# Moving the small norm arithmetic of the linear stage from GpSimd to VectorE

## The diff under test

The small number is added by DVE instead of POOL, right behind the moments. POOL raises the sum to the power -0.5 and does nothing else for the norms of this stage. DVE then makes the shift as one instruction, mean times -1 times `rstd`, in place of POOL's product and subtraction. DVE's instruction for the shift of the layer norm stands behind the second add of the pair in the same body, and that for the routing behind the products of the next body. Both norms of the stage are changed, in the class of each; the two classes get the same three functions, apart from one semaphore's name.

```diff
+    def vector_epsilon(self, dve, b):
+        dve.wait_ge(self.moments_done, b + 1)
+        at_least(dve, self.rstd_done, b)
+        dve.tensor_scalar(self.shifted[:, :], self.moments[:, :, 1], EPS, None, ALU.add).then_inc(self.shifted_done, 1)
+
+    def gpsimd_power(self, pool, b):
+        pool.wait_ge(self.shifted_done, b + 1)
+        at_least(pool, self.rows_done, b)
+        pool.tensor_tensor(self.rstd[:, :], self.shifted[:, :], self.power[:, :], ALU.pow).then_inc(self.rstd_done, 1)
+
+    def vector_shift(self, dve, b):
+        dve.wait_ge(self.rstd_done, b + 1)
+        at_least(dve, self.rows_done, b)
+        dve.scalar_tensor_tensor(self.shift[:, :], self.moments[:, :, 0], -1.0, self.rstd[:, :], ALU.mult, ALU.mult)\
+            .then_inc(self.shift_done, 1)
...
@@ -1594,6 +1626,7 @@
             def moments(b):
                 at_least(dve, norm.shift_done, b)
                 norm.vector_moments(dve, b)
+                norm.vector_epsilon(dve, b)
 
             def products(b, n):
 
@@ -1660,6 +1693,8 @@
                 choose(t - 3, 17)
                 if valid(t + 1):
                     products(t + 1, 1)
+                if valid(t - 1):
+                    route.vector_shift(dve, t - 1)
                 choose(t - 3, 18)
                 if valid(t + 1):
                     add_twos(t + 1)
@@ -1684,6 +1719,8 @@
                 choose(t - 2, 12)
                 if valid(t + 5):
                     combine(t + 5, 1)
+                if valid(t + 4):
+                    norm.vector_shift(dve, t + 4)
                 choose(t - 2, 13, 14)
                 if valid(t + 5):
                     statistics(t + 5)
@@ -1703,15 +1740,11 @@
                     dve.wait_ge(x_done, t + 1)
                     route.vector_statistics(dve, t)
                     route.vector_moments(dve, t)
+                    route.vector_epsilon(dve, t)
             route.vector_tables(dve)
 
         @block.gpsimd
         def _(pool):
-            def shift(b):
-                at_least(pool, norm.rows_done, b)
-                norm.gpsimd_rstd(pool, b)
-                norm.gpsimd_shift(pool, b)
-
             norm.gpsimd_setup(pool)
             pool.memset(norm.zero[:, :], 0.0).then_inc(norm.power_set, 1)
             pool.wait_ge(norm.power_set, 2)
@@ -1727,9 +1760,9 @@
                 if valid(t - 4):
                     route.gpsimd_scatter(pool, t - 4, (2, 3))
                 if valid(t + 4):
-                    shift(t + 4)
+                    norm.gpsimd_power(pool, t + 4)
                 if valid(t):
-                    route.gpsimd_shift(pool, t)
+                    route.gpsimd_power(pool, t)
                 if valid(t - 3):
                     route.gpsimd_scatter(pool, t - 3, (0, 1))
```

More of the change, by code:

```diff
@@ L500, in gpsimd_setup, with vector_epsilon, gpsimd_power, vector_shift @@
         pool.wait_ge(self.consts_set, 1)
+    def vector_epsilon(self, dve, b):
+        dve.wait_ge(self.moments_done, b + 1)
+        at_least(dve, self.rstd_done, b)
+        dve.tensor_scalar(self.shifted[:, :], self.moments[:, :, 1], EPS, None, ALU.add).then_inc(self.eps_added, 1)
+    def gpsimd_power(self, pool, b):
+        pool.wait_ge(self.eps_added, b + 1)
+        at_least(pool, self.rows_done, b)
+        pool.tensor_tensor(self.rstd[:, :], self.shifted[:, :], self.power[:, :], ALU.pow).then_inc(self.rstd_done, 1)
+    def vector_shift(self, dve, b):
+        dve.wait_ge(self.rstd_done, b + 1)
+        at_least(dve, self.rows_done, b)
+        dve.scalar_tensor_tensor(self.shift[:, :], self.moments[:, :, 0], -1.0, self.rstd[:, :], ALU.mult, ALU.mult)\
+            .then_inc(self.shift_done, 1)
     def gpsimd_shift(self, pool, b):
```

## The program it belongs to

```python
def _layernorm(x, axis=-1, eps=1e-05):
    m = jnp.mean(x, axis=axis, keepdims=True)
    v = jnp.var(x, axis=axis, keepdims=True)
    return (x - m) / jnp.sqrt(v + eps)
...
    x = x + _L0_attn_a_ref(_layernorm(x, axis=-1), ...)
    x = x + _L0_ffn_ref(_layernorm(x, axis=-1), ...)
    x = x + _L0_attn_b_ref(_layernorm(x, axis=-1), ...)   # linear attention
    x = x + _L0_ffn_ref(_layernorm(x, axis=-1), ...)      # two of eight experts for each token
```

## Where the time went without the edit

| | |
|---|---|
| time, median of 3 runs | 1398.45 us (1394.78 to 1400.02) |
| the profiled execution | 1400.9 us |
| its span | 1399.1 us |
| busy in the span: PE, DVE, ACT, POOL | 1141.5, 864.7, 758.2, 705.5 us |
| idle of ACT ahead of the routed rows in 910 to 1130 us, put down to POOL | 40.4 us |
| idle of POOL ahead of the route's first add in 910 to 1130 us, put down to DVE | 23.8 us |

### Profiler output for the unedited kernel

How to read it: one execution, slowest core, us unless ns; L and a number is a source line. 1 busy time by engine, 2 the same in 40 slices (tenths; PEclk the granted TensorE clock), 3 DMA queues, 4 the chain that set the end, 5 groups by cost and what they waited for, 6 DMA issues and landing times. The chain is left out here.

```text
span 1399.1 us, 22779 instructions
## 1 busy us (share of the span) xinstructions
PE 1141.5 (82%) x5932; PEld 697.0 (50%) x5932; DVE 864.7 (62%) x2517; ACT 758.2 (54%) x1712; POOL 705.5 (50%) x897
## 2 busy tenths in 40 slices
PE   1889988898989888891899995699888732999895
PEld 0433333333333333331788884466566522877774
DVE  1677777888777877724343442799877850344444
ACT  1177767777767676661455552465455411554442
POOL 3211133343333353334477776226878773776665
PEclk9999989999989989885899998799989955999998
DMA  4325254233323332201677773302211123788886
GB/s 154 62 49 118 48 110 81 64 64 63 65 61 63 64 75 59 43 22 62 193 226 226 225 225 101 116 31 75 64 34 39 40 78 95 223 247 279 258 273 186
DMA packets 106319, 159.51 MB, mean 114 GB/s; under 512 B 23557, under 2 KB 54938, under 8 KB 106192
## 3 DMA queue, kind: packets, MB, share of 16 engines
q1 hardware_dynamic: 86608, 119.74, 33.5%
q0 software_dynamic: 17280, 34.13, 7.3%
q10 hardware_dynamic: 2304, 4.20, 0.8%
HBM read 91.05 MB, written 47.26 MB: 99 GB/s over the span
## 5 line engine op out<-in xcount | busy, mean ns | idle before, releaser
L961 DVE TENSOR_REDUCE a_neg_max<-a_max 128x1 f32<-128x512 f32 x512 | 338.8, 682 | 114.5 <-PE a_max L718 111.5
L877 ACT ACTIVATE a_probs<-a_score 128x512 f32<-128x512 f32 x512 | 295.9, 596 | 126.6 <-PE a_score L741 124.1
L1367 POOL DMA_INDIRECT token_rows<-f_y_rows,f_rows x284 | 279.7, 985 | 143.2 <-issue 87.8
L741 PE MATMUL a_score<-q_stack,k_stack 64*128 64x512 f32 x512 | 232.0, 505 | 20.0 <-ACT a_probs L877 19.4
L718 PE MATMUL a_max<-k_stack,q_stack 64*128 64x512 f32 x512 | 235.4, 518 | 5.2 <-DMA k_stack<-a_k_lo 4.3
L1314 DVE TENSOR_TENSOR f_act<-f_silu,f_main 128x256 f32<-128x256 f32 x142 | 59.7, 421 | 230.5 <-ACT f_silu L1277 230.5
L741 PEld LDWEIGHTS a_score<-q_stack,k_stack 64*128 64x128 f32 x512 | 92.6, 202 | 187.1 <-ACT a_probs L877 142.9
L753 PE MATMUL a_pv<-a_probs,a_v_ones 128*32 128x512 f32 x1024 | 157.3, 686 | 0.2
L522 POOL DMA_INDIRECT sorted_rows<-a_r_rows,a_r_places x128 | 124.1, 970 | 62.4 <-issue 35.5
L1234 PE MATMUL f_main<-f_x_turned,f_weights 128*128 128x256 f32 x568 | 148.9, 385 | 0.1
L522 POOL DMA_INDIRECT sorted_rows<-b_r_rows,b_r_places x128 | 129.3, 1010 | 37.3 <-issue 37.0
(11 more groups left out here) (300 smaller groups left out, 2070.0 us busy)
## 6 DMA issues: line engine op xcount, KB each, us to landing
f_weights<-packs SPq DMA_DIRECT2D x142, 312.0 KB, 3.3
f_rows<-sorted_rows SPq DMA_DIRECT2D x142, 132.0 KB, 2.9
q_stack<-a_q_hi SPq DMA_DIRECT2D x64, 128.0 KB
k_stack<-a_k_hi SPq DMA_DIRECT2D x64, 128.0 KB
b_pair<-token_rows SPq DMA_DIRECT2D x32, 256.0 KB, 3.0
f_pair<-token_rows SPq DMA_DIRECT2D x32, 256.0 KB, 3.7
token_rows<-f_y_rows,f_rows POOLq DMA_INDIRECT x284
x_all<-in_x SPq DMA_DIRECT2D x16, 256.0 KB, 5.1
```

The costliest lines, as they stand in the source:

```text
L741: pe.matmul(score_ps[i % 2][:, :], stacked_head(k_stack, q, h)[:, c * P:(c + 1) * P], stacked_head(q_stack, q, h), start=True, stop=True). ...
L877: act.activation(probs[i % (2 * BURST)][:, :], score_ps[i % 2][:, :], ACT.Exp, scale=HEAD ** -0.5)\
L961: dve.tensor_reduce(neg_max[:, h, c:c + 1], max_ps[j % 3][:, :], AX.X, ALU.max, negate=True)\
L1367: pool.indirect_dma_start(out=dispatch.token_rows[:, :], out_offset=bass.IndirectOffsetOnAxis(ap=rows[n][:, c, AT_ID:AT_ID + 1].bitcast(U3 ...
```

## Measured

The edit cost 3.8% of the run time.

The changed kernel takes 1449.61 us (median of 4 runs, 1448.61 to 1455.61) against 1399.24 us for the kernel before on the same chip: a ratio of 1.038, 95% interval 1.0337 to 1.0423. It is slower by about 50 us.

A forecast was written before the change was run, and what follows sets the result against it. The prediction saw no engine full alone in the linear stage, but DVE held in its order behind POOL's scatters: 5 us in each of eight bodies, 40, plus about 6 before them, gave 1444 us, range 1415 to 1470.

The forecast's parts named there:

- where it would happen: Linear stage, bodies 4 to 11: DVE would stand at the layer norm's shift until POOL finished eight scatters and the power.
- the loss of one body: Bodies where scatters and the layer norm's shift meet: 5 us lost per body, 40 us over eight bodies.
- DVE's stand: At the layer norm's shift, behind the pair's second add: DVE would wait some 8 us for POOL's power.
- the allowance of about 1 us for scatters that start earlier: In the body shown: earlier scatters would give back perhaps 1 us of a delay of about 4.5 us.
- The other bodies of a pair: The body of each pair whose scatters wait for nothing: it would lose 5 to 7 us.
- 6 us for the bodies ahead of the scatters: Bodies before 4 to 11, taken as bound by DVE: they would add about 6 us.
- four more instructions at 0.25 us each: DVE in each body: four small added instructions, estimated at 0.25 us each, about 1 us per body.
- the total: Whole kernel: 1444 us, range 1415 to 1470, with slower given a chance of 0.87.
- The other side that was named: Linear stage: PE and ACT hide DVE's stand and POOL's relief comes through, 1382 us; faster was given 0.07.
- POOL's relief: POOL per body: two adds, two products and two subtractions removed, about 1.7 us, over some ten bodies.

## Review

### Why the prediction was right, and which of its terms were off

**The main cause.** In the changed kernel DVE needs POOL's power for the layer norm's shift, and that shift stands in the middle of DVE's order. DVE stands there until POOL has come through the eight scatters that are queued ahead of the power: 5.8 us in bodies with even numbers and 3.2 to 4.3 in the others, 37 us in the eight bodies (4 to 11) in which scatters and shift meet. The independent work behind that instruction waits as well, and so does POOL afterwards for the routing's variances, 42.2 us in the eight bodies instead of 2.6. The eight bodies grew from 119.3 to 154.3 us. With the same instructions but the shift at the end of the body, they took 118.8 us and the kernel 1403.9; with the shift left in place and the power moved ahead of four of the scatters, 123.4 and 1403.8. Both are level with the kernel before, at ratios of 1.0042 (1.0 to 1.0085) and 1.0016 (0.9962 to 1.0069). With the routing's half of the change alone the kernel took 1404.5 us, a ratio of 1.0027 (0.9981 to 1.0073), and with the layer norm's half alone the stage, from DVE's first instruction to the last scatter, grew by 29.9 of the 33.4 us. So the loss is the layer norm's, not the routing's.

A wait in DVE's order held the instructions behind it, too: the statistics that started 0.08 us after the shift needed nothing from POOL and had been held for 5.8 us. The Trainium skill, "PSUM — Partial Sum Buffer", section "Engine vs sequencer instructions", calls the queues of ScalarE, VectorE and GpSimd strict FIFO, and the trace agrees.

The granted clock of TensorE in the eight bodies fell from 0.96 to 0.85. That is not what DVE waited for: there its waits for ACT and PE fell from 11.9 to 5.0 us, and those for POOL rose from nothing to 38.3. That the clock took no part at all is not shown.

**Right: where it would happen.** The prediction named the instruction, the queue in front of it and the eight bodies. It said slower, by about 45 us, to 1444 us; measured were 1449.6 and, repeated, 1443.1.

**Too large: the loss of one body.** The prediction took DVE's stand, its wait at the shift, as some 8 us and the loss as 5 us per body, 40 in all. Measured were stands of 5.8 and 3.2 to 4.3 us and a loss of 4.4 us per body, 35.0 in all. One term that was mis-sized is the allowance of about 1 us for scatters that start earlier. In the body of the kernel before that the prediction read from, POOL came to its scatters 2.4 us after the places were ready, being busy with the small arithmetic; in the change it starts them 0.29 us after the places. That gave back 2.1 us. The other bodies of a pair were given a loss of 5 to 7 us and lost 3.7 to 5.4, as DVE has its routing steps to do there and stands only 3.2 to 4.3 us.

The body that the prediction read from was also unlike the others. Two more of its rows in the trace of before, the places and a wait of DVE:

```profile
1011.67 0.34 DVE L427 TENSOR_REDUCE b_r_places<-b_r_at 128x8 uint32<-128x64 f32 x2
...
1021.77 0.76 DVE L1606 TENSOR_TENSOR b_features<-b_proj,b_features 128x256 f32<-128x256 f32 x2 [3.27 <-ACT b_features L1547]
```

From one reciprocal of DVE to the next it took 20.1 us, where the other three of the eight bodies with even numbers took 14.9, 16.4 and 14.9. PE had idled 2.07 us there for the routed rows, then ran at the lower of its two clock levels (1.2 GHz) from 1017 to 1023 us, and DVE waited 3.27 us for ACT and 1.55 for PE. In the change this body took 20.8 us, as did each even one. So it lost 0.7 us itself, and the other three 4.3 to 5.9. Against the kernel before with only DVE's new instructions added, where every even body took 15.1 us and the eight 115.2, the loss is 39.1 us, close to the 40 foretold. So part of the miss of 5 us may lie in the one execution of before that was profiled.

**Wrong: 6 us for the bodies ahead of the scatters.** The step was that bodies bound by DVE pay for four more instructions at 0.25 us each. Up to body 4 the stage lost 1.3 us (-1.2 and +2.5). The added instructions measured 0.16 to 0.17 us each and 8.9 us more DVE busy time in all, and with them alone the kernel took 1399.4 us, a ratio of 0.9989 (0.9941 to 1.0038).

**Right in part by luck: the total.** The stage was forecast at 46 us more and took 33.4 more. The other 14.5 us between the two profiles lie in code that the change leaves alone: 6.4 ahead of the stage and 8.1 behind it. In a second execution of the same kernel they were 6.6 and 1.6. The forecast of the time thus fell close by a sum that was 12.6 us too large in the stage and by time that it did not know of. What holds the kernel some 6 us back ahead of the stage is not settled.

**The other side that was named.** POOL's relief, put at 1.7 us a body, was to come through, giving 1382 us. It measured 1.5 us a body (23.8 over 16) and does not come through, even without the stand: with the shift at the end of the body POOL does the same reduced work, the stage is 298.1 us against 301.0, and the time is not below that of before. POOL's busy time was not what set the pace of the bodies. Neither taking POOL's small operations away nor adding DVE's moved the time: a stage is read by the wait that ends last, not by who is busiest. The Trainium skill, "Perfetto Trace Analysis", section "Optimization Strategy", says to find the gaps on the engine and the semaphore that each gap waits for, and here that is what found the 37 us.

### What to carry to other kernels

When a step of a chain is moved to another engine, its cost can be the place that it takes in that engine's order, far more than its own duration: an instruction of 0.16 us held DVE for 5.8. Read the price from several bodies, as a single one can be out of the ordinary. Look in the trace of the kernel before for the time at which the producer delivers, and place the consumer behind it, or move the producer ahead of the long work in its own queue. Either move took the whole loss back here, but neither made the kernel faster than before.

### What the runs showed of the hardware

A scatter on POOL (an indirect DMA that it issues) took longer beside some instructions of DVE. Two rows of the timeline of after:

```profile
1021.86 0.95 DVE L1665 TENSOR_TENSOR b_sums<-b_parts 128x768 f32<-128x768 f32 x1
...
1021.96 1.68 POOL L554 DMA_INDIRECT sorted_rows<-b_r_rows,b_r_places  x1 [0.30 <-issue]
```

The scatter beside DVE's sum, which has two SBUF inputs, took 1.68 us; the 38 in this trace that ran while DVE stood idle took 0.95 to 0.96. The 16 that overlapped this sum took 1.03 to 1.69. The Trainium skill, "GPSIMD Engine Reference", section "Key points", says that POOL shares its SBUF interfaces with VectorE and that instructions with two SBUF inputs contend; the trace fits that, with up to 0.7 us here, but no run isolates it.

The parts of the kernel that lie outside the stage, the same in all the kernels, differed by up to 21 us: 1091.8 to 1112.7 us in the eight profiles. A difference of 10 us between two kernels is read from the stage, not from the total.
